# LSTM and mixture kernel: f and g in one scale with pair sums, two products of i ahead of h's low half, VectorE's seed copies in another order

## The diff under test

The high part of f and g now multiplies h_lo into one column of the pair and h_hi times 4096 (`h_hi_lo`, a new plane of `hh`, made by ScalarE) into the other, so that both columns have one scale: the scan becomes a plain reduction of pairs, the seeds are multiplied by a row of factors (`seed_unit`: one for g and f, another for o and i), and the tanh of f and g take another scale. TensorE takes two products of i, where it took two of o, ahead of its wait for h_lo. VectorE's order behind h is c's copy, i's seeds, h_lo, o's seeds, where it was c's copy, h_lo, i's seeds; o's seeds stood ahead of h_hi before.

Some places that only rename or allocate are cut.

```diff
@@ -115,7 +115,7 @@
         i_sum, o_sum = (parts[q].rearrange("p (c j) -> p c j", j=PARTS)[:, :, PARTS - 1] for q in (I, O))
         gf_seed = gates.rearrange("p (q n) -> p q n", n=BANK)[:, 0:O, 0:HC * PARTS]
 
-        g_sum, f_sum = (beside(q, HC * PARTS) for q in (G, F))
+        g_sum, f_sum = (beside(q, HC) for q in (G, F))
         tf = beside(F, HC, BESIDE + 32)
         fac, cs = (beside(I, HC * 3, BESIDE + 32 * j).rearrange("p (c j) -> p c j", j=3) for j in (0, 1))
         tc = beside(I, HC, BESIDE + 64)
@@ -164,20 +164,20 @@
         scale = sb("scale", [P, 4, 3])
         tops, s_wh, s_wx, s_xin = scale[:, 0, :], scale[:, 3, 0:1], scale[:, 3, 1:2], scale[:, 3, 2:3]
 
-        sc = sb("sc", [P, 7])
-        unit, two_unit, to_tanh, half_lo, s_wh_lo, wh_g, wh_g_lo = (sc[:, j:j + 1] for j in range(7))
+        sc = sb("sc", [P, 8])
+        unit, two_unit, to_tanh, half_h, s_wh_lo, wh_g, wh_g_lo, to_tanh_lo = (sc[:, j:j + 1] for j in range(8))
+        seed_unit = sb("seed_unit", [P, GATES])
         xw_scale = sb("xw_scale", [P, 2])
 
         largest = sb("largest", [P, MAX_OF])
         first_banks = (*(gates[:, q * BANK:(q + 1) * BANK] for q in (G, F)), up_sh, up_rt, xw_next, gates[:, O * BANK:(O + 1) * BANK])
         wh_times_lo = xw[:, TS * GATES:TS * GATES + KC * H4].rearrange("p (k n) -> p k n", k=KC)
-        hw0 = sb("hw0", [P, GATES])
-        hh = sb("hh", [P, KC, 2, B], F16)
-        h_lo, h_hi = hh[:, :, 0, :], hh[:, :, 1, :]
+        hw0, hw_zero = sb("hw0", [P, GATES]), sb("hw_zero", [P, GATES])
+        hh = sb("hh", [P, KC, 3, B], F16)
+        h_lo, h_hi_lo, h_hi = (hh[:, :, j, :] for j in range(3))
         h32 = sb("h32", [P, 2, HS, HC])
         seeds = sb("seeds", [P, 2, HS, GATES, PARTS])
 
-        part_fac = sb("part_fac", [P, HC, PARTS])
         addend = sb("addend", [P, HC, 3])
         c_now = sb("c_now", [P, HC])
         to = sb("to", [P, HC])
...
@@ -297,8 +298,9 @@
 
             def stage(q, first):
 
-                g.tensor_tensor(seeds[:, q % 2, :, :, 1].rearrange("p s g -> p (s g)"), xw[:, first],
-                                unit.broadcast_to([P, HS * GATES]), ALU.mult).then_inc(s_staged, 1)
+                g.tensor_tensor(seeds[:, q % 2, :, :, 1], xw[:, first].rearrange("p (s g) -> p s g", g=GATES),
+                                seed_unit[:].rearrange("p (o g) -> p o g", o=1).broadcast_to([P, HS, GATES]),
+                                ALU.mult).then_inc(s_staged, 1)
 
             def piece(q, tile):
 
...
@@ -357,22 +359,20 @@
                     act.wait_ge(s_hi, 4)
                 activation(dst, src, ACT.Identity, scale=by).then_inc(s_hi, 1)
 
-            act.wait_ge(s_scale, 6)
+            act.wait_ge(s_scale, 8)
             by_unit = nc.scalar.alloc_register("by_unit")
             nc.scalar.reg_load(by_unit, to_tanh[0:1, :].bitcast(U32))
-
-            def last_of(sums):
-
-                return sums.rearrange("p (c j) -> p c j", j=PARTS)[:, :, PARTS - 1]
-
-            def lstm(s):
+            by_unit_lo = nc.scalar.alloc_register("by_unit_lo")
+            nc.scalar.reg_load(by_unit_lo, to_tanh_lo[0:1, :].bitcast(U32))
+
+            def lstm(s, n, final=False):
 
                 act.wait_ge(s_sum, 3 * s + F_OF)
-                activation(tf, last_of(f_sum), ACT.Tanh, scale=by_unit).then_inc(s_tanh, 1)
+                activation(tf, f_sum, ACT.Tanh, scale=by_unit_lo).then_inc(s_tanh, 1)
 
                 act.wait_ge(s_sum, 3 * s + G_OF)
-                activation(addend[:, :, 0:2], last_of(g_sum).rearrange("p (c o) -> p c o", o=1).broadcast_to([P, HC, 2]),
-                           ACT.Tanh, scale=by_unit).then_inc(s_scan, 1)
+                activation(addend[:, :, 0:2], g_sum.rearrange("p (c o) -> p c o", o=1).broadcast_to([P, HC, 2]),
+                           ACT.Tanh, scale=by_unit_lo).then_inc(s_scan, 1)
 
                 act.wait_ge(s_mulio, 2 * s + I_OF)
                 activation(fac[:, :, 1], i_sum, ACT.Tanh, scale=by_unit).then_inc(s_scan, 1)
@@ -382,6 +382,10 @@
 
                 act.wait_ge(s_sum, 3 * s + C_OF)
                 activation(tc, cs[:, :, 2], ACT.Tanh, scale=0.5).then_inc(s_tanh, 1)
+
+                if not final:
+                    act.wait_ge(s_hhi, n + 2)
+                    activation(h_hi_lo, h_hi, ACT.Identity, scale=LO).then_inc(s_hhl, 1)
 
             def first_tile(s):
 
...
@@ -485,11 +489,10 @@
             v.memset(x_part[1][:], 0.0).then_inc(s_warm, 1)
             link(v.memset(wx_part[1][:, 0, 0:BESIDE], 0.0))
             link(v.memset(seeds[:], 0.0))
-            link(v.memset(part_fac[:, :, 0], 0.0))
-            link(v.memset(part_fac[:, :, 1], 1.0 / LO))
             link(v.memset(ones[:], 1.0))
+            link(v.memset(hw_zero[:], 0.0))
             link(v.memset(c_now[:], 0.0))
-            link(v.memset(half_lo, 0.5 / LO))
+            link(v.memset(half_h, 0.5 / LO))
             link(v.memset(hh[:], 0.0))
             dve.wait_ge(s_lw0, 16)
             v.tensor_reduce(wmax[:, 0:1], wh_sb[:, 0, :], AX.X, ALU.max, apply_absolute_value=True).then_inc(s_setup, 1)
@@ -512,7 +515,12 @@
             for dst, by in ((wh_g, 2.0), (wh_g_lo, 2.0 * LO), (s_wh, 1.0), (s_wh_lo, LO), (unit, 2.0)):
                 v.tensor_scalar(dst, scale[:, 2, 0:1], 2.0 ** 13 * by, None, ALU.mult).then_inc(s_scale, 1)
             link(v.tensor_scalar(two_unit, scale[:, 2, 0:1], 2.0 ** 15, None, ALU.mult))
-            v.reciprocal(to_tanh, two_unit).then_inc(s_scale, 1)
+            v.tensor_scalar(seed_unit[:, 0:O * HC], scale[:, 2, 0:1].broadcast_to([P, O * HC]), LO * 2.0 ** 14, None,
+                            ALU.mult).then_inc(s_scale, 1)
+            v.tensor_scalar(seed_unit[:, O * HC:GATES], scale[:, 2, 0:1].broadcast_to([P, GATES - O * HC]), 2.0 ** 14, None,
+                            ALU.mult).then_inc(s_scale, 1)
+            link(v.reciprocal(to_tanh, two_unit))
+            v.tensor_scalar(to_tanh_lo, to_tanh, 1.0 / LO, None, ALU.mult).then_inc(s_scale, 1)
             dve.wait_ge(s_xwp0, 1)
             done[0] += 1
             v.tensor_copy(hw0[:, HC:GATES], acc_lg[:, HC:GATES]).then_inc(s_link, 1)
@@ -545,10 +553,12 @@
             dve.wait_ge(s_xwc0, MC)
             v.tensor_tensor(xw[:, 0:GATES], xw[:, 0:GATES], hw0[:], ALU.add).then_inc(s_xwc0, 1)
 
+            first_seed = gates.rearrange("p (q n) -> p q n", n=BANK)[:, :, 0:HC * PARTS].rearrange("p q (c j) -> p q c j", j=PARTS)
             dve.wait_ge(s_xwc0, MC + 1)
-            first_seed = gates.rearrange("p (q n) -> p q n", n=BANK)[:, :, 0:HC * PARTS].rearrange("p q (c j) -> p q c j", j=PARTS)
-            v.tensor_scalar(first_seed[:, :, :, 1], xw[:, 0:GATES].rearrange("p (q c) -> p q c", c=HC), unit, None,
-                            ALU.mult).then_inc(s_hhi, 1)
+            dve.wait_ge(s_scale, 8)
+            link(v.tensor_copy(first_seed[:, :, :, 0], hw_zero[:].rearrange("p (q c) -> p q c", c=HC)))
+            v.tensor_tensor(first_seed[:, :, :, 1], xw[:, 0:GATES].rearrange("p (q c) -> p q c", c=HC),
+                            seed_unit[:].rearrange("p (q c) -> p q c", c=HC), ALU.mult).then_inc(s_hhi, 1)
             v.memset(hw0[:], 0.0).then_inc(s_hlo, 1)
 
             lg, nl, e, num, dn, sg, mask, t0, t1, t2 = (rt[:, j, :] for j in range(10))
@@ -657,7 +667,7 @@
 
             def summed(dst, q):
 
-                return v.tensor_tensor_scan(dst, part_fac[:].rearrange("p c j -> p (c j)"), parts[q], 0.0, ALU.mult, ALU.add)
+                return v.tensor_reduce(dst, parts[q].rearrange("p (c j) -> p c j", j=PARTS), AX.X, ALU.add)
 
             def lstm(s, tile, ch=None, final=False):
                 piece, at = s // HS, s % HS
...
@@ -690,7 +700,6 @@
                     router(ROUTER_OP[(s, IN_STEP)], tile, ch)
                 dve.wait_ge(s_tanh, 3 * n + TO_OF)
                 v.tensor_scalar(to1[:], to[:], 1.0, LO, ALU.add, ALU.mult).then_inc(s_own, 1)
-                v.tensor_copy(parts[O], seeds[:, piece % 2, at, O * HC:I * HC, :].rearrange("p c j -> p (c j)"))
 
                 dve.wait_ge(s_tanh, 3 * n + TC_OF)
                 if not final:
@@ -702,18 +711,19 @@
                 if final:
 
                     dve.wait_ge(s_own, 2 * n + 2)
-                    v.scalar_tensor_tensor(x_new[:, :, TT - B:TT], by_batch(h_now), half_lo, x_sb[:, :, NTOK - B:NTOK],
+                    v.scalar_tensor_tensor(x_new[:, :, TT - B:TT], by_batch(h_now), half_h, x_sb[:, :, NTOK - B:NTOK],
                                            ALU.mult, ALU.add).then_inc(s_xt, 1)
                     return
 
                 if at == HS - 1:
                     dve.wait_ge(s_staged, tile * PIECES + piece + 2)
                 v.tensor_scalar(c_now[:], cs[:, :, 2], 0.5, None, ALU.mult)
+                v.tensor_copy(parts[I], seeds[:, piece % 2, at, I * HC:GATES, :].rearrange("p c j -> p (c j)")).then_inc(s_seeded, 1)
 
                 dve.wait_ge(s_own, 2 * n + 2)
```

(33 more changed lines are left out.)

## The computation

```python
def step(carry, xw_t):                       # 1024 times, one after the other
    prev_h, prev_c = carry                   # (2, 256) each
    a = xw_t + prev_h @ Wh                   # Wh: (256, 1024)
    i = sigmoid(a[:, :256]);      f = sigmoid(a[:, 256:512])
    o = sigmoid(a[:, 512:768]);   g = tanh(a[:, 768:])
    next_c = f * prev_c + i * g
    next_h = o * tanh(next_c)
    return (next_h, next_c), next_h
...
x = x + scan(step)                           # xW = x @ Wx + b goes in as xw_t
x = x + mixture(x)                           # 2 shared experts, top 2 of 8 routed ones
```

## The kernel as it stood

| | |
|---|---|
| time, median of 3 runs | 1883.25 us (1883.18 to 1883.30) |
| span of the profiled execution, first to last instruction | 1881.0 us |
| mean granted TensorE clock in it | 0.998 |
| TensorE busy, matmuls | 1807.7 us, 96% |
| TensorE busy, weight loads | 1605.0 us, 85% |
| VectorE busy | 1543.4 us, 82% |
| ScalarE busy | 855.9 us, 46% |
| GpSimd busy | 121.8 us, 6% |
| chain that ended last, by engine | VectorE 44%, TensorE 41%, ScalarE 10%, issue 5% |

### Its profile

How to read it: one execution, slowest core, us unless ns; L and a number is a source line. 1 busy time by engine, 2 the same in 40 slices (tenths; PEclk the granted TensorE clock), 3 DMA queues, 4 the chain that set the end, 5 groups by cost and what they waited for, 6 DMA issues and landing times.

```text
span 1881.0 us, 111282 instructions
## 1 busy us (share of the span) xinstructions
PE 1807.7 (96%) x45655; PEld 1605.0 (85%) x45655; DVE 1543.4 (82%) x13319; ACT 855.9 (46%) x5545; POOL 121.8 (6%) x404
## 2 busy tenths in 40 slices
PE   9999999999999999999999999999999999999999
PEld 8888888888888888888888888888888888888888
DVE  7888888888888888888888888888888888888885
ACT  4564444444444444444444444444444444444442
POOL 0000000000000000000000000000000000000000
PEclk9999999999999999999999999999999999999999
DMA  3300000000000000000000000000000000000000
GB/s 134 97 26 4 4 7 4 7 4 4 6 4 7 4 4 7 4 6 4 7 4 4 7 4 7 4 4 7 4 7 4 4 7 4 7 4 7 4 4 7
DMA packets 8448, 20.85 MB, mean 11 GB/s; under 512 B 1280, under 2 KB 5760, under 8 KB 7552
## 3 DMA queue, kind: packets, MB, share of 16 engines
q1 hardware_dynamic: 7504, 13.60, 2.2%
q10 hardware_dynamic: 432, 0.13, 0.0%
HBM read 11.63 MB, written 2.10 MB: 7 GB/s over the span
## 4 chain that ended last, share of the span: by engine, by line
DVE 44%; PE 41%; ACT 10%; issue 5%; DVEq 0%; PEldq 0%
PE gates L860 16%; DVE gates L676 8%; DVE gates L660 8%; ACT gates L371 7%; PE gates L878 7%; DVE to L692 7%; PE gates L867 6%; DVE addend L672 5%; DVE hh L697 4%; DVE gates L693 3%; DVE gates L688 3%; PE acc_lg L904 2%; PE up_rt L898 2%; PE gates L886 2%; DVE hid_rt L645 2%
## 5 line engine op out<-in xcount | busy, mean ns | idle before, releaser
L878 PE MATMUL gates<-hh,wh_lo 128*128 128x24 f16 x8184 | 783.1, 183 | 0.0
L878 PE MATMUL gates<-hh,wh_hi 128*128 128x24 f16 x8184 | 783.1, 183 | 0.0
L878 PEld LDWEIGHTS gates<-hh,wh_hi 128*128 128x128 f16 x8184 | 549.4, 96 | 0.0
L878 PEld LDWEIGHTS gates<-hh,wh_lo 128*128 128x128 f16 x8184 | 548.3, 95 | 0.0
L371 ACT ACTIVATE gates<-gates 128x4 f32<-128x4 f32 x1024 | 161.8, 158 | 825.2 <-DVE gates L660 824.8
L860 PEld LDWEIGHTS gates<-hh,wh_lo 128*128 128x128 f16 x8184 | 271.6, 96 | 266.6 <-DVE hh L697 264.7
L886 PE MATMUL gates<-hh,wh_small 128*128 128x2 f16 x8184 | 489.0, 164 | 0.0
L860 PE MATMUL gates<-hh,wh_lo 128*128 128x24 f16 x8184 | 380.3, 184 | 68.7 <-DVE hh L697 14.0
L660 DVE TENSOR_TENSOR_SCAN gates<-part_fac,gates 128x8 f32<-128x8 f32 x2048 | 295.6, 179 | 157.8 <-PE gates L867 132.4
L867 PE MATMUL gates<-hh,wh_hi 128*128 128x4 f16 x8184 | 370.3, 171 | 0.0
L886 PEld LDWEIGHTS gates<-hh,wh_small 128*128 128x128 f16 x8184 | 349.4, 96 | 0.0
(11 more groups left out here) (231 smaller groups left out, 2592.4 us busy)
## 6 DMA issues: line engine op xcount, KB each, us to landing
sw_sb<-sw SPq DMA_DIRECT2D x6, 512.0 KB, 4.0
rw_sb<-rw SPq DMA_DIRECT2D x2, 1024.0 KB, 5.7
rw_sb<-rw SPq DMA_DIRECT2D x4, 512.0 KB, 3.7
x_sb<-xT SPq DMA_DIRECT2D x1, 1920.0 KB, 9.5
outT<-osb SPq DMA_DIRECT2D x15, 128.0 KB, 2.2
wh_sb<-wh SPq DMA_DIRECT2D x2, 512.0 KB, 4.3
wx_sb<-wx SPq DMA_DIRECT2D x1, 1024.0 KB, 6.8
x_sb<-xT SPq DMA_DIRECT2D x1, 128.0 KB, 4.6
```

Of the source, the lines that this page charges most:

```text
L878: mm(copies(q, m, LOW_COPIES)[:, :, :, 1], part, hh[:, c, half:half + 1, :].broadcast_to([P, LOW_COPIES, B]), start=False, stop=False, ski ...
```

## Timing with the edit

The kernel now needs 3.4% more time.

The changed kernel took 1947.51 us (median of 4 runs, 1947.27 to 1950.3) against 1883.26 us before: a ratio of 1.0342, 95% interval 1.0327 to 1.0357. It is 64 us, or 63 ns a step, slower. The profiled execution took 1947.27 us, its span is 1945.1 us, and the granted clock is 0.998 as before.

A forecast was written before the change was run, and what follows sets the result against it. The prediction took one serial chain of 1023 LSTM steps of 1.79 us to bound the kernel. Its terms, 25 - 22 - 5 + 5 = +3 ns a step, about +3 us, gave 1886 us, in a range of 1865 to 1906.

The forecast's parts named there:

- the second wait ahead of f's high products: TensorE's added wait before f's high products: may cost 5 ns a step.
- ScalarE's product: ScalarE's new product of h_hi: should end 0.10 us before it is needed.
- h's low half behind the copy of i's seeds: On VectorE, low half and f's high products start 0.03 to 0.04 us later, TensorE's queue hiding about 0.01: plus 25 ns.
- The pair sum: Sum of f: the scan's 179 ns becomes a reduction put at 157: minus 22 ns a step.
- o's seeds: Their copy leaves the place ahead of h's high half on VectorE: a gain of at most 5 ns a step.
- the way to a faster kernel that the prediction named: o's seed copy was what held h's high half, which then starts 0.02 us earlier: time near 1865 us.

## Afterwards

### Why the prediction was wrong

The forecast was 1886 us, in a range of 1865 to 1906, with slower as the likeliest side. The measured time is 1947.5 us: the side was right, the size of the loss was missed some twentyfold (3 us forecast, 64 measured). The side was right by luck: the forecast's small sum was above zero because h's low half came later, and the two costs that made up 57 of the 64 us stood in it at 5 ns and not at all.

**The main cause: the second wait ahead of f's high products.** The prediction gave this second wait 5 ns a step, and this is the step that failed: it cost some 39 ns a step, 40 us of the 64. TensorE's first high product of f, the first that reads h's low half, now has two semaphores to wait for, one for that half and one for ScalarE's product of h's high half times 4096. One wait sits on its weight load, and the other became an instruction of the queue, which starts 37 ns after ScalarE's product ends, takes 51 ns, and is followed by the weight load 25 ns later and the first product 31 ns behind that. The products' load therefore starts 113 ns after ScalarE's end, and a load that carries its wait itself starts 50 to 54 ns after its producer. With the wait moved onto the product just ahead, where it is the only one, the changed kernel took 1907.5 us instead of 1947.5: 40 us of the loss. With the two waits merely exchanged, so that the later of the two producers got the separate instruction, it took 1986.7 us. ScalarE's product itself is not late: it ends 401 ns after the start of h's high half, and 401 + 54 = 455 ns is before the 475 at which the load started in the kernel before. The prediction had it end 0.10 us before it is needed; it ended 35 ns before h's low half, which also has to be there. It took 208 ns, where ScalarE's f32 operations in the step take 158 to 179, but that alone would still have been hidden.

**The term that was not in the sum at all: the layout of h.** The tile of h's halves went from two planes to three, so the pair that the high products read for the second 128 rows starts at byte 12 instead of 8. With a fourth, unused plane it starts at 16, and the kernel took 1930.4 us instead of 1947.5: 17 us. In the trace the last product of g went from 174 to 186 ns and back, and in the changed kernel only the products that read the second 128 rows were this slow (186 ns each, against 174 and 177 for the others of g). The Trainium skill, SBUF — State Buffer, section Specifications (TRN2), says that SBUF has cachelines of 16 bytes and that each cross to a new line pays a penalty; the measured times agree, since the 8 bytes from 12 to 19 lie on two such lines, and those from 8 to 15 or from 16 to 23 on one, if the tile itself starts on a line, which isn't shown. The products that read one plane alone took 183 to 185 ns with either layout. The runs show that the place of the bytes matters. They don't vary it further, and so can't tell the crossing of a line from a start that isn't a multiple of 8 bytes, which 12 is not either.

**h's low half behind the copy of i's seeds: the right mechanism, a size too large.** The prediction had f's high products 25 ns later. The low half started 22 ns later but took 153 ns instead of 161, so its end moved by 14. The start was near the forecast, though one of its readings was not sound: the 0.08 us behind the copy of o's seeds was no measure of that copy, since the next operation there waited for the tanh of c, and in the changed kernel the operation behind the copy of i's seeds starts 0.07 us after it. With VectorE's order and the early products of i alone in the old kernel, the time was 1896.0 us against 1884.0: 12 us. The high products' load moved by the same 15 ns as the low half's end there, so TensorE's queue hid nothing of it, where the prediction had it hide 0.01 us. Inside the changed kernel this term is hidden behind the longer wait, and undoing it there gave 3 us.

**The pair sum: too optimistic.** The prediction put the reduction that replaces the scan at 157 ns from one with a single result in SBUF, 152 ns, and took off 22 ns a step. It took 175 against the scan's 179, so there are 4 ns to be had. With the three costs (the second wait, the layout, VectorE's order) taken out together, the change came to 1881.3 us against 1883.1, which is no clear gain.

**o's seeds: right.** The prediction doubted that their copy held h's high half, and allowed 5 ns. The high half starts 33 ns after the end of the tanh of c, as it did before: nothing was freed, and the way to a faster kernel that the prediction named isn't there.

The terms a step, up to the start of g's sum, which came 950 ns after the start of h's high half where it was 880: load 25 ns later and the product 13 ns less close behind it by the separate wait, 17 ns by the layout (5 in the spacing of the products and 12 in the last one), 14 ns by h's low half, together 69 of the 70 that the traces show; the shorter reduction and small shifts take the step to 63 ns more. Measured in time, the wait gave 40 us, the layout 17 and VectorE's order 12, less 2 for the whole of the rest: 67 against 64 us. The order is the term that doesn't carry over: by subtraction, only 9 us are left for it beside the other two, and not 12. In the kernel with all three undone h's low half still ended 3 ns later than in the kernel before (425 against 422 ns), which accounts for about this difference; what delays it wasn't tried.

### What to carry to other kernels

A second semaphore in front of one instruction of the chain is not a small cost, here 40 us in 1023 steps: put the earlier producer's wait on an instruction a little ahead that has none, and look in the trace for rows of EVENT_SEMAPHORE that were not there before. When a tile gets another plane, look at where the slices that a matmul reads now start; an unused plane bought back 17 us. And count a gain taken from another form's duration as nothing until that form is seen: the pair reduction gave 4 ns, not 22.

### What the runs showed of the hardware

- A wait in an instruction of its own on TensorE's queue: its row starts 36 to 40 ns after the producer's end, always 51 ns long, then 25 ns to the load and 31 to the product. Of two waits written one after the other, the last got the separate instruction, with either order of writing.
- A wait on the weight load itself: 50 to 54 ns after the producer's end, whether the producer was ScalarE or VectorE, and the product mostly 4 to 16 ns behind its load.
- Multiplying 128x4 f16 by a constant took ScalarE 208 ns; its operations on 128x4 f32 out of PSUM took 158 to 174. Why wasn't tried.
- The product of g that reads the second 128 rows' pair of planes (128x28, f16) took 174 ns where the pair's 8 bytes started at byte 8 or 16 of the tile, and 186 where they started at byte 12.
